# Order of two waits in each step of a recurrence, and three pieces of side work moved between steps

## The chip, the cores and the metric

The kernel runs on one core of one Trainium2 chip. The metric is the device time of one execution in microseconds; the median of three runs stands below. A core has TensorE (PE; its weight loads are shown as PEld), VectorE (DVE), ScalarE (ACT), GpSimd (POOL) and SyncE (SP), each with an instruction queue of its own. They wait for each other on semaphores.

## The reference

Input x has 16 sequences of 128 time steps and 128 channels. Two layers are added to it in turn. The first is a low-rank conditioned projection with a gelu, followed by a feed-forward block with ternary weights; all time steps are independent there. The second is a gated recurrence along the time axis, followed by a mixture of 32 small experts of which each token takes the one with the largest router logit:

```
Z = sigmoid(xz + H @ Whz.T + bhz)
R = sigmoid(xr + H @ Whr.T + bhr)
H_tilda = tanh(xh + R * H @ Whh.T + bhh)
H_new = Z * H + (1.0 - Z) * H_tilda
Y = H_new @ Whq.T + bhq
```

`R * H @ Whh.T` is `(R * H) @ Whh.T`. The recurrence runs 128 times in sequence, for all 16 sequences at once.

## The kernel before

Channels lie on the 128 partitions and tokens along the free axis. The span starts with about 24 us of setup: loads, the first layer's projection with `weff` (made by VectorE at L579 from TensorE's products of L924), the ternary weights, and the first feed-forward chunk. Then come K = 8 stages (k = 0 to 7) of 16 steps each (t = 0 to 15). "Step 5 of the fourth stage" below is k = 3, t = 5. A stage runs three things interleaved: the recurrence of its own 16 time steps, the feed-forward block of the next stage's tokens (`feed`, not in the last stage) and the experts of the previous stage's tokens (`experts`, not in the first).

Matrix operands are split into two float16 parts, a high one and a low one (`rh_p`, `zh_p`, `m_p`; index 0 and 1), and a product is three short matmuls (`product`, L914 to L919, 16 columns each). H_new is never formed for the products: z*h (`zh_p`) and (1-z)*candidate (`m_p`) enter as separate sums.

One step, by engine:

- TensorE (L996 to L1012) adds the products with `zh_p` and `m_p` to the banks of r and z; the last of them waits for `m_lo`. Then come side products (L1014 to L1042), then the candidate's products (L1047 to L1053), which wait for `rh_hi`, `keep_made` and, for the last, `rh_lo`; then more side products (L1055 to L1073).
- ScalarE makes r (`r_sb`, L394), z (L398) and 1-z (`keep`, L399), does side work, makes the candidate (`cand`, L419), and does side work again.
- VectorE makes rh's high half (L706), rh (L707), zh's high half (L709), the low half of rh (L711), zh (L713), its low half (L715), does side work (L718 to L735), then after the candidate m's high half (L738), m (L739), its low half (L741) and the new h (`hist`, L743), and side work again.

The order on each engine is the order of the code; nothing reorders it. A wait is written as `wait_ge` ahead of the instruction. Where two waits precede one instruction, the program gets a separate semaphore instruction for one of them.

Names of the side work that the change touches: `turn_masks` (L843) transposes the router's penalties on TensorE into the bank that ScalarE copies at L328 and L331 into `mask`; L331 signals `masks_made`. `ffn_out` (L799) adds two products of 256 columns for the next stage, each j behind `ffn_lo` (VectorE's `hid_lo`, L472). `expert_bias2` (L862) waits for `masks_made` and opens the experts' output bank with three products of 256 columns with `b2part`, the experts' second bias in three bfloat16 parts on partitions 64 to 95. `first_early` (L642) makes these parts on VectorE during the first stage; `x1_low` (L459) makes a low half there in steps 7 and 8. `expert_offset` (L855) adds the masks to an expert's hidden bank with one product of 256 columns between the candidate's products, at `HIDDEN_AT` (t = 6 to 13) and `LAST_HIDDEN_AT` (t = 4 to 7, 9 to 12 of the last stage). `project` adds such a product in the same place at t = 14 and 15.

Of the kernel before, what the change touches and what calls it, by code (L numbers as in the profile page):

```python
# [31 lines left out]
NF = FF // C  # L32
# [31 lines left out]
def build(nc, xT, xsT, vT, early, vectors, ffn, gru, gate_bias, consts, expand, router,  # L64
          w1, w2, bias1, bias2, outT):
    ctx = ExitStack()
    with ctx:
# [6 lines left out]
        def sem(name):  # L74
            return ctx.enter_context(nc.semaphore(name))
# [139 lines left out]
        r_made, z_made, keep_made, cand_made, h_made = (sem(n) for n in  # L215
            ("r_made", "z_made", "keep_made", "cand_made", "h_made"))
# [227 lines left out]
        def _(dve):  # L444
# [197 lines left out]
            def first_early(t):  # L642
                if t == 1:
                    dve.wait_ge(router_in, 16)
                    nc.vector.tensor_copy(router_hi[:], router_sb[:, 0, :]).then_inc(router_hi_made, 1)
                if t == 2:
                    dve.wait_ge(router_hi_made, 1)
                    nc.vector.tensor_tensor(router_lo[:], router_sb[:, 0, :], router_hi[:],
                                            ALU.subtract).then_inc(router_lo_made, 1)
                if t == 3:  # L650
                    nc.vector.tensor_copy(ident[:], const_sb[:, 0:128]).then_inc(ident_made, 1)
                if t == 4:
                    dve.wait_ge(b2_in, 16)
                    nc.vector.tensor_copy(b2part[MASK_ROWS, 0, :], b2_sb[MASK_ROWS, :]).then_inc(b2_step, 1)
                if t == 5:
                    dve.wait_ge(b2_step, 1)
                    nc.vector.tensor_tensor(b2res[MASK_ROWS, 0, :], b2_sb[MASK_ROWS, :],
                                            b2part[MASK_ROWS, 0, :], ALU.subtract).then_inc(b2_step, 1)
                if t == 6:
                    dve.wait_ge(b2_step, 2)  # L660
                    nc.vector.tensor_copy(b2part[MASK_ROWS, 1, :], b2res[MASK_ROWS, 0, :]).then_inc(b2_step, 1)
                if t == 11:
                    dve.wait_ge(b2_step, 3)
                    nc.vector.tensor_tensor(b2res[MASK_ROWS, 1, :], b2res[MASK_ROWS, 0, :], b2part[MASK_ROWS, 1, :], ALU.subtract).then_inc(b2_step, 1)
                if t == 12:
                    dve.wait_ge(b2_step, 4)
                    nc.vector.tensor_copy(b2part[MASK_ROWS, 2, :], b2res[MASK_ROWS, 1, :]).then_inc(b2_step, 1)
                if t == 13:
                    dve.wait_ge(b1_step, 1)
                    nc.vector.tensor_tensor(b1res[:, 0, :], b1_sb[:], b1part[:, 0, :], ALU.subtract).then_inc(b1_step, 1)  # L670
                if t == 14:
                    dve.wait_ge(b1_step, 2)
                    nc.vector.tensor_copy(b1part[:, 1, :], b1res[:, 0, :]).then_inc(b1_step, 1)
                if t == 15:
                    dve.wait_ge(b1_step, 4)
                    nc.vector.tensor_copy(b1part[:, 2, :], b1res[:, 1, :]).then_inc(b1_step, 1)
# [19 lines left out]
            for k in range(K):  # L696
                par, experts, feed, last = k % 2, k > 0, k < K - 1, k == K - 1
                hidden_at = LAST_HIDDEN_AT if last else HIDDEN_AT
                for t in range(STEPS):
                    p, q = t % 2, (t + 1) % 2  # L700
                    h_old, h_new = hist_col(par, t - 1), hist_col(par, t)
                    step = k * STEPS + t

                    dve.wait_ge(r_made, step + 1)
                    dve.wait_ge(h_made, step + 1)
                    nc.vector.tensor_tensor(rh_p[:, p, 0, :], r_sb[:, p, :], h_old, ALU.mult).then_inc(rh_hi, 1)  # L706
                    nc.vector.tensor_tensor(rh[:, p, :], r_sb[:, p, :], h_old, ALU.mult).then_inc(rh_full, 1)  # L707
                    dve.wait_ge(z_made, step + 1)
# [21 lines left out]
                    if k == 0:  # L730
                        first_early(t)
# [48 lines left out]
        def _(pe):  # L780
# [18 lines left out]
            def ffn_out(n, j):  # L799
                w = wq16[:, 1, j * 128:(j + 1) * 128]  # L800
                if j == 0 and n >= 3:
                    pe.wait_ge(res_made, n - 2)
                pe.wait_ge(ffn_lo, (n - 1) * NF + j + 1)
                mm(O_bank[:, 0:N], w, hid_hi[:, j, :], start=(j == 0), stop=False)  # L804
                i = mm(O_bank[:, 0:N], w, hid_lo[:, j, :], start=False, stop=(j == NF - 1))
                if j == NF - 1:
                    i.then_inc(ffn_out_mm, 1)
# [26 lines left out]
            def router_logits(q):  # L834
                pe.wait_ge(y_lo_made, q + 1)
                for i in range(2):
                    out, tok = L_bank[:, N + i * E:N + (i + 1) * E], slice(i * 128, (i + 1) * 128)
                    mm(out, y_lo[:, tok], router_hi[:], start=True, stop=False)
                    mm(out, y_hi[:, tok], router_hi[:], start=False, stop=False)
                    ins = mm(out, y_hi[:, tok], router_lo[:], start=False, stop=True)  # L840
                ins.then_inc(logit_mm, 1)

            def turn_masks(q):  # L843
                pe.wait_ge(pen_made, 2 * q + 2)
                for i in range(2):
                    ins = nc.tensor.transpose(maskT_ps[:, i * 128:(i + 1) * 128], pen[:, i, :], ident[:])
                ins.then_inc(turn_mm, 1)
# [42 lines left out]
            def last_hidden(h, c):  # L890

                if h == 1 and c % 2 == 0:
                    pe.wait_ge(last_lo, c // 2 + 1)
                out = last_hid_bank[c // 2][:, (c % 2) * 128:(c % 2 + 1) * 128]
                block_c = slice(c * 128, (c + 1) * 128)
                three(out, w1_hi[:, block_c], w1_lo[:, block_c], y_last_hi[:, h, :], y_last_lo[:, h, :],
                      False, start=True)
                if c == 0:
                    pe.wait_ge(last_masks, 2 * h + 2)
                mm(out, expand_off[:, block_c], mask_last[:, h, :], start=False, stop=True).then_inc(last_hid_mm, 1)  # L900
# [82 lines left out]
            for k in range(K):  # L983
                par, experts, feed, last = k % 2, k > 0, k < K - 1, k == K - 1
# [5 lines left out]
                for t in range(STEPS):  # L990
                    q = t % 2
                    step = k * STEPS + t
# [23 lines left out]
                        whq(k - 1, 1)  # L1016
                    if experts and t == 1:
                        router_logits(k - 1)
                    if experts and t == (3 if last else 5):
                        turn_masks(k - 1)  # L1020
                    if feed and 2 <= t < 2 + NF:
                        ffn_out(k + 1, t - 2)
                    if k == 1 and t == 6:
                        pe.wait_ge(b1_rows, 48)
                        pe.wait_ge(pen_ones, 2)
# [15 lines left out]
                    if last and 13 <= t:  # L1041
                        last_hidden(0, [0, 1, 3][t - 13])  # L1042

                    pe.wait_ge(rh_hi, step + 1)
                    pe.wait_ge(keep_made, step + 1)
                    c_out = ZH_bank[par][:, N + t * B:N + (t + 1) * B]
                    product(c_out, 2, rh_p[:, q, 0, :])  # L1047
                    if experts and t in hidden_at:
# [8 lines left out]
                    if feed and t == 4:  # L1057
                        for gate in range(GATES):
                            project_bias(1 - par, gate)
                    if experts and t == (4 if last else 6):  # L1060
                        expert_bias2(k - 1)
                    if experts and t - 1 in hidden_at:
                        expert_out(k - 1, hidden_at.index(t - 1))
# [70 lines left out]
```

## Time and profile before

| what | value |
|---|---|
| median of three runs | 287.98 us (287.57 to 288.27) |
| the profiled execution | 288.27 us, span 286.5 us |
| TensorE matmul busy | 243.9 us (85%) |
| VectorE busy | 235.2 us (82%) |
| ScalarE busy | 130.3 us (45%) |
| TensorE's mean granted clock | 0.78 of 2.4 GHz |
| chain that ended last | PE 53%, DVE 28%, ACT 12%, issue 6%, DMA 1% |

The span runs from the core's first instruction to its last. Busy shares count side work too. A timeline row gives start and duration in us, engine, line, operation, output<-input and shape; a bracket gives the idle time before it and what released it. Matmuls are pipelined: their durations overlap, and the distance between two starts tells what one occupies. "EVENT_SEMAPHORE" is a separate wait instruction. TensorE's clock is either 1.2 or 2.4 GHz.

### The profile page before, as it was taken

The page shows a single profiled execution, that of the slowest core. Times are in us where ns is not written, and L with a number is a line of the kernel's source. Part 1 is how long each engine was busy: PE and PEld are TensorE (multiplying, and loading weights), DVE is VectorE, ACT ScalarE, POOL GpSimd, SP SyncE. Part 2 cuts the span into 40 slices and gives each one's busy share as a digit, 9 for nine tenths or more (in the row PEclk, how much of TensorE's full clock was granted, in tenths as well). Part 3 has the DMA queues.
Part 4 walks back from the last instruction along what each step waited for, and adds up shares of the span by engine and source line. Part 5 has one row for each costly group of instructions (what it writes and reads, how often), then busy time and mean ns, then how long its engine had stood idle before and what let it go on. Part 6 is the DMA issues. An engine that isn't in the chain of part 4 may idle for free.

```text
span 286.5 us, 8339 instructions
## 1 busy us (share of the span) xinstructions
PE 243.9 (85%) x2834; PEld 168.6 (59%) x2834; DVE 235.2 (82%) x1552; ACT 130.3 (45%) x695; POOL 14.5 (5%) x19
## 2 busy tenths in 40 slices
PE   5987865889988998889888998899888988699895
PEld 5964643566555665566565655566556556466674
DVE  5895899888988888898879898888889887878753
ACT  1164545355435644455336543564436533334332
POOL 2691000000000000000000000000000000000000
PEclk9999555555997579956998599958985699777769
DMA  6930000000000000000000000000000000000000
GB/s 157 360 130 3 1 2 1 2 1 3 2 1 22 0 3 2 18 5 2 0 3 21 0 5 0 22 2 0 3 22 0 3 0 3 21 1 3 0 21 18
DMA packets 3369, 6.20 MB, mean 22 GB/s; under 512 B 757, under 2 KB 2093, under 8 KB 3200
## 3 DMA queue, kind: packets, MB, share of 16 engines
q1 hardware_dynamic: 2480, 3.86, 4.2%
q10 hardware_dynamic: 768, 1.72, 1.8%
q8 instruction: 22, 0.36, 0.6%
q14 instruction: 19, 0.16, 0.2%
q0 software_dynamic: 80, 0.11, 0.1%
HBM read 4.63 MB, written 1.05 MB: 20 GB/s over the span
## 4 chain that ended last, share of the span: by engine, by line
PE 53%; DVE 28%; ACT 12%; issue 6%; DMA 1%
PE ZH L919 8%; PE R L919 7%; PE R L918 6%; DVE m_p L738 6%; ACT r_sb L394 6%; DVE rh_p L706 5%; ACT cand L419 4%; PE ZH L918 4%; PE O L804 3%; DVE rh_p L711 2%; PE F L859 2%; DVE zh_p L715 2%; DVE hid_lo L472 2%; PE O L867 2%; PE F L786 2%
## 5 line engine op out<-in xcount | busy, mean ns | idle before, releaser
L394 ACT ACTIVATE r_sb<-R 128x16 f32<-128x16 f32 x128 | 23.4, 183 | 70.7 <-PE R L919 70.7
L419 ACT ACTIVATE cand<-ZH 128x16 f32<-128x16 f32 x128 | 23.5, 183 | 59.5 <-PE ZH L919 58.9
L919 PE MATMUL R<-m_p,gru_hi 128*128 128x16 f16 x256 | 45.7, 179 | 0.0
L919 PE MATMUL ZH<-rh_p,gru_hi 128*128 128x16 f16 x256 | 43.4, 180 | 2.0
L919 PE MATMUL ZH<-m_p,gru_hi 128*128 128x16 f16 x256 | 41.7, 172 | 0.0
L918 PEld LDWEIGHTS ZH<-rh_p,gru_lo 128*128 128x128 f16 x128 | 13.0, 102 | 38.4 <-DVE rh_p L706 34.4
L919 PEld LDWEIGHTS ZH<-rh_p,gru_hi 128*128 128x128 f16 x256 | 26.6, 105 | 15.2 <-DVE rh_p L711 4.4
L918 PE MATMUL ZH<-rh_p,gru_lo 128*128 128x16 f16 x128 | 23.3, 182 | 14.1 <-DVE rh_p L706 5.5
L738 DVE TENSOR_TENSOR m_p<-keep,cand 128x16 f16<-128x16 f32 x128 | 22.2, 174 | 14.5 <-ACT cand L419 13.2
L706 DVE TENSOR_TENSOR rh_p<-r_sb,hist 128x16 f16<-128x16 f32 x128 | 22.4, 175 | 13.8 <-ACT r_sb L394 5.7
L918 PE MATMUL R<-m_p,gru_lo 128*128 128x16 f16 x128 | 23.7, 185 | 9.5 <-DVE m_p L738 1.6
L919 PEld LDWEIGHTS R<-m_p,gru_hi 128*128 128x128 f16 x256 | 26.1, 102 | 5.0
L918 PE MATMUL R<-zh_p,gru_lo 128*128 128x16 f16 x127 | 24.4, 192 | 2.1
L919 PEld LDWEIGHTS ZH<-m_p,gru_hi 128*128 128x128 f16 x256 | 25.9, 103 | 0.1
L741 DVE TENSOR_TENSOR m_p<-m,m_p 128x16 f16<-128x16 f32 x128 | 22.4, 175 | 4.4
L715 DVE TENSOR_TENSOR zh_p<-zh,zh_p 128x16 f16<-128x16 f32 x128 | 22.4, 175 | 4.4
L919 PE MATMUL R<-zh_p,gru_hi 128*128 128x16 f16 x254 | 25.1, 172 | 0.0
L919 PE MATMUL ZH<-zh_p,gru_hi 128*128 128x16 f16 x254 | 25.1, 171 | 0.0
L399 ACT ACTIVATE keep<-ZH 128x16 f32<-128x16 f32 x128 | 24.6, 192 | 0.0
L918 PEld LDWEIGHTS R<-m_p,gru_lo 128*128 128x128 f16 x128 | 12.7, 99 | 19.0 <-DVE m_p L738 17.2
L510 DVE SCALAR_TENSOR_TENSOR hid_lo<-F,hid_hi 128x256 f16<-128x256 f32 x56 | 23.4, 418 | 0.0
L398 ACT ACTIVATE z_sb<-ZH 128x16 f32<-128x16 f32 x128 | 22.8, 178 | 0.8 <-PE ZH L919 0.8
(243 smaller groups left out, 775.9 us busy)
## 6 DMA issues: line engine op xcount, KB each, us to landing
x_sb<-xT SPq DMA_DIRECT2D x4, 256.0 KB, 7.8
xs_sb<-xsT SPq DMA_DIRECT2D x1, 1024.0 KB, 10.9
outT<-res SPq DMA_DIRECT2D x7, 128.0 KB, 1.9
ffn_sb<-ffn ACTq DMA_DIRECT2D x1, 512.0 KB, 6.3
w_sb<-w ACTq DMA_DIRECT2D x1, 512.0 KB, 10.7
w_sb<-w SPq DMA_DIRECT2D x1, 512.0 KB, 10.2
gru_sb<-gru ACTq DMA_DIRECT2D x1, 448.0 KB, 9.2
expand_sb<-expand ACTq DMA_DIRECT2D x1, 128.0 KB, 9.6
```

The source lines that it names most:

```text
L394: nc.scalar.activation(r_sb[:, p, :], R_bank[par][:, t * B:(t + 1) * B], ACT.Sigmoid).then_inc(r_made, 1)
L398: nc.scalar.activation(z_sb[:, p, :], z_in, ACT.Sigmoid).then_inc(z_made, 1)
L399: nc.scalar.activation(keep[:, p, :], z_in, ACT.Sigmoid, scale=-1.0).then_inc(keep_made, 1)
L419: nc.scalar.activation(cand[:, p, :], ZH_bank[par][:, N + t * B:N + (t + 1) * B], ACT.Tanh).then_inc(cand_made, 1)
L510: nc.vector.scalar_tensor_tensor(out=hid_lo[:, c % 4, :], in0=F_bank[c % 2][:, 0:N], scalar=0.0, in1=hid_hi[:, c % 4, :], op0=ALU.max, op1 ...
L706: nc.vector.tensor_tensor(rh_p[:, p, 0, :], r_sb[:, p, :], h_old, ALU.mult).then_inc(rh_hi, 1)
L715: nc.vector.tensor_tensor(zh_p[:, q, 1, :], zh[:, q, :], zh_p[:, q, 0, :], ALU.subtract).then_inc(zh_lo, 1)
L738: nc.vector.tensor_tensor(m_p[:, q, 0, :], keep[:, p, :], cand[:, p, :], ALU.mult).then_inc(m_hi, 1)
L741: nc.vector.tensor_tensor(m_p[:, q, 1, :], m[:, q, :], m_p[:, q, 0, :], ALU.subtract).then_inc(m_lo, 1)
L804: mm(O_bank[:, 0:N], w, hid_hi[:, j, :], start=(j == 0), stop=False)
L918: mm(out, gru_lo[:, WHR + gate, :], part, start=False, stop=False, skip_group_check=True)
L919: return mm(out, gru_hi[:, WHR + gate, :], part, start=False, stop=low, skip_group_check=True)
```

## The change

Five edits, no operation added or removed:

- On VectorE, ahead of L706 in each step, the two waits change places in the code.
- On TensorE, ahead of the candidate's first product (L1047) in each step, the two waits change places in the code.
- `ffn_out` is issued ahead of `turn_masks`. Both fall together at t = 5 of the six stages k = 1 to 6.
- `expert_bias2` of the last stage is issued at t = 3 instead of t = 4.
- The second part of `b2part` is made at t = 8 of the first stage instead of t = 6.

```diff
-                if t == 6:
+                if t == 8:
                     dve.wait_ge(b2_step, 2)
                     nc.vector.tensor_copy(b2part[MASK_ROWS, 1, :], b2res[MASK_ROWS, 0, :]).then_inc(b2_step, 1)
...
+                    dve.wait_ge(h_made, step + 1)
                     dve.wait_ge(r_made, step + 1)
-                    dve.wait_ge(h_made, step + 1)
                     nc.vector.tensor_tensor(rh_p[:, p, 0, :], r_sb[:, p, :], h_old, ALU.mult).then_inc(rh_hi, 1)
...
+                    if feed and 2 <= t < 2 + NF:
+                        ffn_out(k + 1, t - 2)
                     if experts and t == (3 if last else 5):
                         turn_masks(k - 1)
-                    if feed and 2 <= t < 2 + NF:
-                        ffn_out(k + 1, t - 2)
...
+                    pe.wait_ge(keep_made, step + 1)
                     pe.wait_ge(rh_hi, step + 1)
-                    pe.wait_ge(keep_made, step + 1)
                     c_out = ZH_bank[par][:, N + t * B:N + (t + 1) * B]
...
-                    if experts and t == (4 if last else 6):
+                    if experts and t == (3 if last else 6):
                         expert_bias2(k - 1)
```

What stands on the engines follows, as the built programs have it. In brackets are the semaphores that a row waits for, those of a separate semaphore instruction ahead of it first.

VectorE, from the end of one step to the start of the next (second stage), before:

```order
L743 TENSOR_TENSOR hist<-zh,m 128x16
L510 SCALAR_TENSOR_TENSOR hid_lo<-F,hid_hi 128x256 [waits exp_hi]
L706 TENSOR_TENSOR rh_p<-r_sb,hist 128x16 [waits h_made,r_made]
L707 TENSOR_TENSOR rh<-r_sb,hist 128x16
L709 TENSOR_TENSOR zh_p<-z_sb,hist 128x16 [waits z_made]
```

and in the changed program:

```order
L743 TENSOR_TENSOR hist<-zh,m 128x16
L510 SCALAR_TENSOR_TENSOR hid_lo<-F,hid_hi 128x256 [waits exp_hi]
L706 TENSOR_TENSOR rh_p<-r_sb,hist 128x16 [waits r_made,h_made]
L707 TENSOR_TENSOR rh<-r_sb,hist 128x16
L709 TENSOR_TENSOR zh_p<-z_sb,hist 128x16 [waits z_made]
```

The semaphore of the separate instruction was `h_made` and is `r_made`; L706 itself carries the other. This is so in all 128 steps.

TensorE, step 5 of the second stage, from the last product for r to the end of the candidate's products, before:

```order
L919 MATMUL R<-m_p,gru_hi 128x16 [waits m_lo]
L919 MATMUL ZH<-m_p,gru_hi 128x16
L846 MATMUL L<-ident,pen 128x128 [waits pen_made]
L846 MATMUL L<-ident,pen 128x128
L804 MATMUL O<-hid_hi,wq 128x256 [waits ffn_lo]
L805 MATMUL O<-hid_lo,wq 128x256
L918 MATMUL ZH<-rh_p,gru_lo 128x16 [waits keep_made,rh_hi]
L919 MATMUL ZH<-rh_p,gru_hi 128x16
L919 MATMUL ZH<-rh_p,gru_hi 128x16 [waits rh_lo]
```

and in the changed program:

```order
L919 MATMUL R<-m_p,gru_hi 128x16 [waits m_lo]
L919 MATMUL ZH<-m_p,gru_hi 128x16
L804 MATMUL O<-hid_hi,wq 128x256 [waits ffn_lo]
L805 MATMUL O<-hid_lo,wq 128x256
L846 MATMUL L<-ident,pen 128x128 [waits pen_made]
L846 MATMUL L<-ident,pen 128x128
L918 MATMUL ZH<-rh_p,gru_lo 128x16 [waits rh_hi,keep_made]
L919 MATMUL ZH<-rh_p,gru_hi 128x16
L919 MATMUL ZH<-rh_p,gru_hi 128x16 [waits rh_lo]
```

The transposes (L846) now stand behind the two products of `ffn_out`, and the separate instruction ahead of L918 waits for `rh_hi` instead of `keep_made`, as in all 128 steps.

TensorE, last stage, from the end of step 3 into step 4, in the changed program; before, the row of L867 was not there but behind the candidate's products of step 4:

```order
L867 MATMUL O<-mask,b2part 128x256 [waits masks_made]
L867 MATMUL O<-mask,b2part 128x256 x2
L918 MATMUL R<-zh_p,gru_lo 128x16 [waits zh_lo]
L919 MATMUL R<-zh_p,gru_hi 128x16 x2
L918 MATMUL R<-m_p,gru_lo 128x16 [waits m_hi]
L919 MATMUL R<-m_p,gru_hi 128x16
L918 MATMUL ZH<-zh_p,gru_lo 128x16
L919 MATMUL ZH<-zh_p,gru_hi 128x16 x2
L918 MATMUL ZH<-m_p,gru_lo 128x16
L919 MATMUL ZH<-m_p,gru_hi 128x16
L919 MATMUL R<-m_p,gru_hi 128x16 [waits m_lo]
```

Three products of 256 columns and the wait for `masks_made` stand ahead of all products for r and z of step 4.

## Rows read from the trace of the kernel before

**Rows 1.** The page: TensorE's granted clock in 40 slices, tenths of 2.4 GHz.

```profile
PEclk9999555555997579956998599958985699777769
```

**Rows 2.** Waits view, whole span: us in total, times, longest us.

```profile
ACT r_sb L394 <- PE R L919: 70.7, 128, 1.0
```

**Rows 3.** Timeline, VectorE, 238.9 to 241.6: start us, us, engine, line, operation.

```profile
239.59 0.18 DVE L706 TENSOR_TENSOR rh_p<-r_sb,hist 128x16 f16<-128x16 f32 x1
239.89 0.17 DVE L711 TENSOR_TENSOR rh_p<-rh,rh_p 128x16 f16<-128x16 f32 x1
241.52 0.18 DVE L706 TENSOR_TENSOR rh_p<-r_sb,hist 128x16 f16<-128x16 f32 x1 [0.41 <-ACT r_sb L394]
```

**Rows 4.** Timeline of the same stretch, ScalarE.

```profile
241.30 0.18 ACT L394 ACTIVATE r_sb<-R 128x16 f32<-128x16 f32 x1 [0.78 <-PE R L919]
```

**Rows 5.** One line's instructions, 241.1 to 241.2: duration ns min/median/max, first, last start.

```profile
L705 DVEq EVENT_SEMAPHORE  x1: 21/21/21, 241.1 to 241.1; - x1
```

**Rows 6.** Timeline near the start: TensorE's matmuls for weff, then VectorE.

```profile
4.20 0.84 PE L924 MATMUL F<-v_sb 16*128 16x128 f32 x3
5.91 0.84 PE L924 MATMUL F<-v_sb 16*128 16x128 f32 x3
...
5.16 0.69 DVE L579 SCALAR_TENSOR_TENSOR weff<-F,wt_sb 128x512 f32<-128x512 f32 x1 [0.52 <-PE F L924]
6.79 0.69 DVE L579 SCALAR_TENSOR_TENSOR weff<-F,wt_sb 128x512 f32<-128x512 f32 x1 [0.93 <-PE F L924]
```

**Rows 7.** Timeline, a step at 1.2 GHz: ScalarE, VectorE, weight loads (PEld), TensorE.

```profile
99.95 0.19 ACT L399 ACTIVATE keep<-ZH 128x16 f32<-128x16 f32 x1
100.02 0.17 DVE L706 TENSOR_TENSOR rh_p<-r_sb,hist 128x16 f16<-128x16 f32 x1
100.25 0.10 PEld L918 LDWEIGHTS ZH<-rh_p,gru_lo 128*128 128x128 f16 x1 [0.29 <-DVE rh_p L706]
100.34 0.37 PE L859 MATMUL F<-mask,expand_off 128*128 128x256 bf16 x1
100.55 0.19 PE L919 MATMUL ZH<-rh_p,gru_hi 128*128 128x16 f16 x1
100.79 0.18 ACT L419 ACTIVATE cand<-ZH 128x16 f32<-128x16 f32 x1 [0.35 <-PE ZH L919]
```

**Rows 8.** Timeline, step 5 of the fourth stage: TensorE, then ScalarE.

```profile
129.10 0.39 PE L804 MATMUL O<-hid_hi,wq 128*128 128x256 f16 x1
129.29 0.42 PE L805 MATMUL O<-hid_lo,wq 128*128 128x256 f16 x1
129.50 0.22 PE L918 MATMUL ZH<-rh_p,gru_lo 128*128 128x16 f16 x1
...
129.16 0.36 ACT L328 COPY mask<-L 32x256 bf16<-32x256 bf16 x1
129.88 0.18 ACT L419 ACTIVATE cand<-ZH 128x16 f32<-128x16 f32 x1 [0.36 <-PE ZH L919]
```

**Rows 9.** Timeline, step 3 of the last stage and the next: ScalarE, TensorE.

```profile
250.38 0.37 ACT L331 ACTIVATE mask<-L 32x256 bf16<-32x256 bf16 x1
...
250.69 0.17 PE L918 MATMUL ZH<-zh_p,gru_lo 128*128 128x16 f16 x1
250.80 0.17 PE L919 MATMUL ZH<-m_p,gru_hi 128*128 128x16 f16 x1
250.91 0.19 PE L919 MATMUL R<-m_p,gru_hi 128*128 128x16 f16 x1
```

**Rows 10.** Timeline, VectorE, steps 6 and 8 of the first stage.

```profile
38.16 0.22 DVE L661 CAST b2part<-b2res 32x128 bf16<-32x128 f32 x1
38.41 0.17 DVE L738 TENSOR_TENSOR m_p<-keep,cand 128x16 f16<-128x16 f32 x1
...
42.02 0.29 DVE L462 TENSOR_TENSOR x_lo<-x,x_hi 128x128 f16<-128x128 f32 x1
42.31 0.17 DVE L738 TENSOR_TENSOR m_p<-keep,cand 128x16 f16<-128x16 f32 x1
```
## The prediction

> **What bounds the kernel now.** I read the page's clock line first [rows 1], then the timeline of single steps, then the semaphore instructions of the two lines that the change touches, and last the places of the moved instructions.
>
> The middle of the span is a recurrence of 128 steps, each a ring of short operations. ScalarE makes r (L394), VectorE multiplies it into rh (L706, L707) and takes its low half (L711), TensorE forms the candidate product, ScalarE takes its tanh (L419), VectorE makes m and its low half (L738, L741), and TensorE closes the ring with the product that r waits for. ScalarE waits for TensorE before each of the 128 activations of r [rows 2]. A step at the fast clock takes 1.93 us, from one L706 to the next [rows 3]. High busy shares mislead here: other work fills the waits of the ring, and what counts is the delay from one ring operation to the next.
>
> The delay that matters first is from the end of r to the start of rh. The activation starts at 241.30 and takes 0.18, and L706 starts at 241.52, so about 0.035 us (0.03 to 0.04) lie between [rows 3, 4].
>
> **What a second wait is.** L706 waits for r_made and h_made. The trace holds one separate semaphore instruction on VectorE for this, at L705; one of them starts at 241.1, before the activation of r has started at 241.30 [rows 4, 5]. So it waits for h_made, which is written last and comes early, and r_made is the wait that L706 itself carries. The order listings in the section on the change agree: of two waits the one written last goes to the separate instruction. In the new program L705 waits for r_made, which comes last, and L706 carries h_made, long there. TensorE likewise: its separate instruction at L1045 waits for keep_made now, and for rh_hi after.
>
> The Trainium skill says the like in "Perfetto Trace Analysis", section "Identifying Dependency Chains": an instruction that waits on several engines may get EventSemaphore instructions ahead of it.
>
> **VectorE's price, once per step.** The trace shows the same arrangement once with the late wait on the separate instruction. The first L579 has the wait for TensorE's matmul on L578: the group of matmuls ends at 5.04 and L579 starts at 5.16, 0.12 later. The second L579 carries the same wait itself: the matmuls end at 6.75 and it starts at 6.79, 0.04 later. The difference is 0.08 [rows 6]. The other engine agrees: from the end of keep (99.95 and 0.19) to the weight load behind L1045 (100.25) it is 0.11, while from the end of rh's high half (100.02 and 0.17) it is 0.06, so there the separate instruction, the later in effect, adds to the way of the wait [rows 7]. I take 0.084 a step for VectorE (0.12 less 0.035). As bounds, 0.05 is the 0.11 less the 0.06 just read, and 0.10 is the 0.08 with rounding on both ends. Everything in the ring behind L706 moves with it, rh's low half included. Two of 128 steps hide it: one in the last stage in which VectorE comes late from the router's maxima, one in which ScalarE's masks hold back the candidate. So 126 steps by 0.084 are **10.6 us**.
>
> **TensorE's price.** The first product of the candidate now starts behind L1045 with rh_hi on it: 0.11 after rh's high half instead of 0.06, 0.055 later. But the last product waits for rh's low half, which starts 0.30 after L706 (239.89 against 239.59) [rows 3], so there is room, unless a 256-column matmul lies between. At 1.2 GHz such a matmul streams for 0.21 (129.29 to 129.50) [rows 8], and from it to the last product, 100.34 to 100.55, there is just this 0.21 [rows 7]: the 0.055 is lost. At 2.4 GHz it needs half, 0.11, and 0.10 of room is left, more than the 0.055. The slow stretches of the clock line (5 is 1.2 GHz, 9 is 2.4) [rows 1] cover about 17 steps with such a matmul in that place: two in the first stage, two or so in each of the next six, four in the last, and one more at the second stage's slow start. 17 by 0.055 are **0.9 us**; 0 and 3 (all 56 such steps) are the bounds.
>
> **ffn_out ahead of turn_masks, six times.** At step 5 of six stages the two 256-column products wait for hid_lo and start at 129.10 and 129.29; the two mask transposes ran in the idle time before them. Now they stand behind: the second product ends streaming at 129.50, the transposes need 0.21 more, and the masks' copy on ScalarE (L328), which ran from 129.16 and sits ahead of the candidate there, can start some 0.2 after their end, near 129.92 [rows 8]. The 0.2 is the way from a product to ScalarE: 100.55 to 100.79, less its 0.03 of streaming [rows 7]. It holds ScalarE for its 0.36 if the candidate must wait for its end, and for less if the two overlap; I take 0.25, an estimate, so the candidate starts near 130.17. Without this it would be at 129.88 plus 0.084. That is 0.2 each, **1.2 us** in all; nothing if the clock were fast there, 0.34 each (2.0) if the copy must end first. I take 1.2, as this step falls into a slow stretch in all six [rows 1].
>
> **expert_bias2 one step earlier, once.** At step 3 of the last stage it waits for masks_made, which L331 gives at 250.75 (250.38 and 0.37). Three 256-column matmuls follow from 250.84 to 251.48 at 1.2 GHz. Queued behind them on TensorE are ten short products of the next step at 0.027 each (four in 0.11, from 250.69 to 250.80), then the one that r waits for: 251.75 instead of 250.91 [rows 9]. That is **0.8 us** (0.5 at 2.4 GHz). At step 4, where it stood, it lay in the wait for the candidate, so nothing comes back.
>
> **b2part's copy, once.** It leaves step 6 of the first stage, where it ran from 38.16 for 0.22 and held m to 38.41, and stands at step 8 behind x1's low half, which runs from 42.02 for 0.29 while m follows at 42.31 [rows 10]. If it starts after its neighbour ends and m after it, m is at 42.56: 0.25 lost there, 0.07 won at step 6, **0.2 us**. It lies on 32 partitions that start at 64. The Trainium skill, "VectorE: DVE Perf Modes", section "Two Vector instructions with no wait between them", says that an instruction which changes the starting quadrant starts only when every earlier one has finished; the gap of 0.03 between its end and m agrees. Had it overlapped its neighbours as others do by 0.08 at each side, the term would be near 0.
>
> **The sum.** 10.6 + 0.9 + 1.2 + 0.8 + 0.2 = 13.7. The profiled execution took 288.27 (span 286.5), 0.29 above the median of 287.98. So 302.0 against that execution, and **301.7 us** against the median.
>
> **The rivals.**
> - The separate instruction costs nothing. This is a reading of the waits as a mere reordering: both must be met, and the later one decides. Then only the moved work stays: 288.0 + 2.2 = 290.2. The rows named above for the price speak against it. The Trainium skill's page "VectorE: DVE Perf Modes", section "The DRAIN you can't avoid", has semaphores on vector instructions costing nothing extra; I read it as of signals, not of a late wait on an instruction of its own. Chance 0.06.
> - It costs only part of 0.084, as the engine's next instruction is decoded during the wait: 0.05 a step gives 6.3 instead of 10.6, so 297.4. Chance 0.05.
> - Faster: if the separate instruction took the wait written first, the swap would take r_made off it, in the ring between L394 and L706. That would win the 0.084 in 126 steps: 288.0 - 10.6 + 2.2 = 279.6. It decides from the point where L705's instruction ends after r and not before it; the row at 241.1 says before. Chance 0.03.
> - The clock. Steps get 4% longer with the same products, so TensorE is less dense, and it has run at 1.2 GHz in the sparse parts of each stage. If it no longer rises in the dense halves, some 50 more steps lose the 0.055 above: 2.8 more, 304.5, and something for every other product on the ring at half the clock. Against it: the dense steps at 1.2 GHz keep TensorE nearly full even at 2.05 us. Chance 0.06.
>
> The forecast has the remaining 0.80, between 298.3 and 304.5: the low end has the moved transposes hidden, no loss on TensorE, and the bias product at 2.4 GHz; the high end has the dearer values. The range goes up to 305.0 for some of the clock case. Not in it are the first three rivals, 0.14. About 0.2% is what a measurement of this kernel can tell from no change: faster 0.03, same 0.01, slower 0.96.
>
> **What would show it.** In the new profile L705's instruction starts about 0.04 after r ends, and L706 about 0.12 after it instead of 0.035, in nearly every step; a fast step lasts 2.01 and not 1.93; L1045's starts after rh's high half, and the weight load 0.11 after it. L419 at step 5 comes 0.2 further behind. In the last stage one step near 3 is longer by 0.8. I am wrong if L706 still follows r by 0.035, if L705's instruction precedes r, or if the clock line loses its fast stretches.

## The result and the profile after

| what | before | after |
|---|---|---|
| median | 288.12 us (4 runs) | 301.69 us (301.12 to 302.43, 4 runs) |
| ratio | | 1.046, 95% interval 1.0435 to 1.0485 |
| profiled execution, span | 288.27, 286.5 us | 301.44, 299.6 us |
| mean granted clock | 0.78 | 0.755 |

The changed kernel is slower by 4.6%. Its page, the parts that answer to what stands above: the clock line [rows 1], the share of the ending chain, and the group of the activation that forms r.

```profile
PEclk9999555555998579857996599756895589559859
...
PE 52%; DVE 27%; ACT 11%; issue 8%; DMA 1%; DVEq 1%
...
L394 ACT ACTIVATE r_sb<-R 128x16 f32<-128x16 f32 x128 | 23.6, 184 | 71.7 <-PE R L919 71.7
```

ScalarE still waits for TensorE before all 128 activations of r, for 71.7 us in all where it was 70.7 [rows 2], so the ring still bounds. "DVEq", VectorE's own sequencer, is new in the chain. Where the time went is seen at L706: the view of that one line, after and then before (duration min/median/max in ns, first and last start; then for what VectorE sat idle, in us and times).

```profile
L706 DVE TENSOR_TENSOR rh_p<-r_sb,hist x128: 154/176/177, 25.0 to 286.3; 128x16 f16<-128x16 f32 x128
...
  ACT r_sb L394: 15.5, 65
```

```profile
L706 DVE TENSOR_TENSOR rh_p<-r_sb,hist x128: 157/176/177, 24.7 to 273.3; 128x16 f16<-128x16 f32 x128
...
  ACT r_sb L394: 5.7, 13
```

The instruction lasts as long as before. From the first to the last it takes 261.4 us instead of 248.6, 12.8 more. So nearly all of the 13.2 us between the two profiled executions lie in the 127 steps, 0.1 each on average. One fast step of the changed kernel, as [rows 3, 4] had one of before: ScalarE and VectorE, then L705's and L1045's separate instructions, each by the view of its line.

```profile
252.59 0.18 ACT L394 ACTIVATE r_sb<-R 128x16 f32<-128x16 f32 x1 [0.78 <-PE R L919]
...
252.88 0.17 DVE L706 TENSOR_TENSOR rh_p<-r_sb,hist 128x16 f16<-128x16 f32 x1 [0.48 <-ACT r_sb L394]
...
253.17 0.10 PEld L918 LDWEIGHTS ZH<-rh_p,gru_lo 128*128 128x128 f16 x1 [0.53 <-ACT keep L399]
253.17 0.17 DVE L711 TENSOR_TENSOR rh_p<-rh,rh_p 128x16 f16<-128x16 f32 x1
```

```profile
L705 DVEq EVENT_SEMAPHORE  x1: 21/21/21, 252.8 to 252.8; - x1
```

```profile
L1045 PEldq EVENT_SEMAPHORE  x1: 51/51/51, 253.1 to 253.1; - x1
```

r ends at 252.77, L705's instruction comes at 252.8 (before: ahead of the activation, [rows 5]) and L706 at 252.88, 0.10 after r instead of 0.035. In nanoseconds of the trace, over all steps, the median is 103 instead of 33. The weight load comes 0.12 after rh's high half, median 115 instead of 58 ns. The median step at the fast clock lasts 1.996 us instead of 1.926. Two of the moved pieces, in the same manner. Step 5 of the fourth stage, the kernel after, TensorE and ScalarE [rows 8]:

```profile
134.37 0.42 PE L805 MATMUL O<-hid_lo,wq 128*128 128x256 f16 x1
...
134.58 0.42 PE L846 MATMUL L<-ident,pen 128*128 128x128 bf16 x2
...
134.79 0.22 PE L918 MATMUL ZH<-rh_p,gru_lo 128*128 128x16 f16 x1
...
135.04 0.36 ACT L328 COPY mask<-L 32x256 bf16<-32x256 bf16 x1 [0.72 <-PE L L846]
...
135.31 0.17 ACT L419 ACTIVATE cand<-ZH 128x16 f32<-128x16 f32 x1
```

The copy now starts 0.76 after L706 (134.28) instead of 0.04, and the candidate 1.03 after it instead of 0.76. And the end of step 3 of the last stage [rows 9]:

```profile
261.99 0.38 ACT L331 ACTIVATE mask<-L 32x256 bf16<-32x256 bf16 x1
...
262.42 0.82 PE L867 MATMUL O<-mask,b2part 128*128 128x256 bf16 x3 [0.68 <-ACT mask L331]
...
263.03 0.22 PE L918 MATMUL R<-zh_p,gru_lo 128*128 128x16 f16 x1
...
263.35 0.17 PE L919 MATMUL R<-m_p,gru_hi 128*128 128x16 f16 x1
```

From the start of L331 to the product that r waits for it is 1.36 us instead of 0.53, with the three products of L867 between.

### The profile page after: what moved, and what is told of

It reads as the page before. It is cut to its first block, busy times and chain, and to the rows that moved or that the text cites. A ratio compares the mean times of both kernels' runs of the same rounds, so it can differ in the third digit from the quotient of the medians.

```text
span 299.6 us, 8339 instructions
## 1 busy us (share of the span) xinstructions
PE 249.2 (83%) x2834; PEld 171.3 (57%) x2834; DVE 234.4 (78%) x1552; ACT 130.4 (44%) x695; POOL 14.8 (5%) x19
## 4 chain that ended last, share of the span: by engine, by line
PE 52%; DVE 27%; ACT 11%; issue 8%; DMA 1%; DVEq 1%
PE ZH L919 7%; PE R L919 6%; PE ZH L918 6%; DVE m_p L738 6%; PE R L918 5%; ACT r_sb L394 5%; DVE rh_p L706 5%; ACT cand L419 4%; PE F L859 2%; DVE zh_p L715 2%; PE O L804 2%; PE F L786 2%; DVE hid_lo L472 2%; PE F L788 2%; PE F L787 2%
## 5 line engine op out<-in xcount | busy, mean ns | idle before, releaser
L394 ACT ACTIVATE r_sb<-R 128x16 f32<-128x16 f32 x128 | 23.6, 184 | 71.7 <-PE R L919 71.7
L919 PE MATMUL ZH<-rh_p,gru_hi 128*128 128x16 f16 x256 | 45.5, 183 | 0.4
L918 PEld LDWEIGHTS ZH<-rh_p,gru_lo 128*128 128x128 f16 x128 | 13.1, 102 | 52.9 <-ACT keep L399 52.2
L918 PE MATMUL ZH<-rh_p,gru_lo 128*128 128x16 f16 x128 | 22.8, 178 | 22.7 <-DVE rh_p L706 22.0
L706 DVE TENSOR_TENSOR rh_p<-r_sb,hist 128x16 f16<-128x16 f32 x128 | 22.4, 175 | 23.7 <-ACT r_sb L394 15.5
L738 DVE TENSOR_TENSOR m_p<-keep,cand 128x16 f16<-128x16 f32 x128 | 22.2, 174 | 16.7 <-ACT cand L419 14.9
L918 PE MATMUL R<-m_p,gru_lo 128*128 128x16 f16 x128 | 23.6, 185 | 10.1 <-DVE m_p L738 3.5
L918 PE MATMUL R<-zh_p,gru_lo 128*128 128x16 f16 x127 | 24.6, 194 | 1.7
L918 PEld LDWEIGHTS R<-m_p,gru_lo 128*128 128x128 f16 x128 | 12.8, 100 | 19.0 <-DVE m_p L738 17.4
```

What stands on the lines that cost most here:

```text
L394: nc.scalar.activation(r_sb[:, p, :], R_bank[par][:, t * B:(t + 1) * B], ACT.Sigmoid).then_inc(r_made, 1)
L738: nc.vector.tensor_tensor(m_p[:, q, 0, :], keep[:, p, :], cand[:, p, :], ALU.mult).then_inc(m_hi, 1)
L918: mm(out, gru_lo[:, WHR + gate, :], part, start=False, stop=False, skip_group_check=True)
L919: return mm(out, gru_hi[:, WHR + gate, :], part, start=False, stop=low, skip_group_check=True)
```

## The experiments

Twelve kernels. "Recurrence" is the time from the first L706 (or its line) to the last in the profiled execution, less that of before (248.6 us). It leaves out setup, which differs by up to 2 us between executions, but not the clock, whose slow stretches begin and end at somewhat different steps in each execution. One step shows this most: the way from step 12 to 13 of the last stage is 2.32 us in the kernel before, where the clock is slow at its start, and 0.22 to 0.33 less in pe_waits, both_waits, act_early, act_late, copy_behind and the changed kernel, where it is fast.

| run | median us | ratio, 95% interval | recurrence |
|---|---|---|---|
| changed kernel | 301.69 | 1.046, 1.0435 to 1.0485 | +12.8 |
| dve_waits | 298.49 | 1.038, 1.0349 to 1.041 | +9.5 |
| pe_waits | 289.05 | 1.0045, 1.0025 to 1.0066 | +0.7 |
| both_waits | 298.77 | 1.0396, 1.0366 to 1.0425 | +10.9 |
| moves_only | 291.42 | 1.0128, 1.0102 to 1.0154 | +3.1 |
| act_late | 296.97 | 1.0287, 1.0269 to 1.0304 | +6.9 |
| act_early | 287.84 | 0.9989, 0.997 to 1.0008 | -0.2 |
| m_late | 311.17 | 1.078, 1.0757 to 1.0804 | +23.2 |
| copy_behind | 301.19 | 1.0435, 1.0407 to 1.0462 | +11.8 |
| shift10 | 301.16 | 1.0452, 1.0411 to 1.0492 | +13.1 |
| shift14 | 302.73 | 1.0487, 1.0436 to 1.0539 | +13.6 |
| before14 | 288.46 | 1.0003, 0.9981 to 1.0025 | -0.3 |
| best | 288.15 | 1.0001, 0.9981 to 1.0021 | -0.5 |

The median of before was 287.99 beside the first four, 288.56 beside the next four and 288.22 beside the last.

### Each part alone

**VectorE's swap**, in the kernel before:

```diff
-                    dve.wait_ge(r_made, step + 1)
                     dve.wait_ge(h_made, step + 1)
+                    dve.wait_ge(r_made, step + 1)
```

> The kernel before with VectorE's two waits at L706 in the other order, nothing else. Theory: the wait for r on the separate instruction costs 0.070 us in each step (103 ns from r's end to L706 in the changed kernel's trace, 33 ns before), 125 steps of which show it: 8.8 us, so 296.9 us, ratio 1.030. Rival (position of a wait costs nothing, the loss is in the moved work and the clock): 288.1. My own price in the prediction was 0.084, which would give 298.7.

298.49 us: the swap alone gives most of the loss, and the reading of a mere reordering (288.1) falls. It is 1.6 above the 296.9 expected. The four dearer steps below are 0.85 of this; another part lies outside the span from first to last instruction, which was 2.6 us short of the whole time in this kernel's runs and 1.8 in those of before (medians). Why is open. L706 starts 102 ns after r in the median step. The price of one step is 0.070, not 0.084; the two steps named in the prediction hide it and so do the first steps of the first two stages, and four steps are dearer by another 0.16 to 0.30, of which more below. 127 by 0.070 is 8.9; with 0.3 less for what is hidden, 0.85 more for the four and 0.1 for the rest it is the 9.5 of the recurrence.

**TensorE's swap**, in the kernel before:

```diff
-                    pe.wait_ge(rh_hi, step + 1)
                     pe.wait_ge(keep_made, step + 1)
+                    pe.wait_ge(rh_hi, step + 1)
```

> The kernel before with TensorE's two waits ahead of the candidate in the other order, nothing else. Theory: rh's high half reaches its weight load 0.115 us after its end instead of 0.057 in all 128 steps, but only steps at 1.2 GHz with a 256-column product between the candidate's products pass it on, about 17 to 20 steps by 0.06: 1.1 us, so 289.2. Rival (it costs as much per step as on VectorE): 128 by 0.058 = 7.4 us, 295.5. Other rival (nothing): 288.1.

289.05 us. The weight load comes 0.058 later in the median step, and 17 steps are longer, by 0.057 in the mean: those with a 256-column product among the candidate's products at the slow clock. In step 6 of the fourth stage of this kernel (TensorE, ScalarE):

```profile
131.97 0.37 PE L859 MATMUL F<-mask,expand_off 128*128 128x256 bf16 x1
...
132.14 0.22 PE L919 MATMUL ZH<-rh_p,gru_hi 128*128 128x16 f16 x1
...
132.42 0.18 ACT L419 ACTIVATE cand<-ZH 128x16 f32<-128x16 f32 x1 [0.40 <-PE ZH L919]
```

L706 of this step starts at 131.60; the 256 columns come 0.37 after it and the candidate 0.82 after it, where before it was 0.32 and 0.76. The other steps have room for it, as the prediction argued. The 17 make 0.97; the recurrence has only 0.7 because the step named above was 0.29 shorter by its clock.

**Both swaps, and the moves without them** (the diffs of the change, taken apart):

> Both swaps of waits, and none of the three moves. Theory: 8.8 and 1.1 and some tenths for more steps at 1.2 GHz, 10.3 us in all, so 298.4. The changed kernel is at 301.7, so the three moves make up the other 3.3 or less (2.6 by the steps' differences). Rival (position costs nothing): 288.1.

> The three moves with the waits in their old order. Theory: step 5 of six stages longer by 0.26 to 0.33 each (0.33 without the 0.07 that gave some room), expert_bias2 0.8 once, b2part's copy 0.2 net: 2.6 to 3.0 us, so 290.9. Rival (position of the waits costs nothing, everything is in the moves): 301.7.

Both came out near what was expected, 0.4 and 0.5 us above it. The parts do not quite add up: 10.88 and 3.05 make 13.9 in the recurrence, and the changed kernel has 12.8. Most of the missing 1.2 (0.87) lies in the six steps t = 5. With the old waits such a step grows by 0.32 to 0.33, and in the changed kernel by 0.33 too (0.37 in one), waits included: there the candidate stands behind L328, and the later start of rh's halves is covered by it.

### Is it the late wait on a separate instruction?

If so, it should cost the same on another engine, and nothing when the long-met wait is the separate one. To L394 of the kernel before, ScalarE's activation of r, comes a second wait for `vec_in`, which was met in the setup; written first it is carried by the activation, and `r_mm` goes to the separate instruction. The control has it written last.

```diff
+                    act.wait_ge(vec_in, 16)
                     act.wait_ge(r_mm, step + 1)
```

> The kernel before, with one more wait ahead of r's activation (L394) on ScalarE, for a semaphore that was met long ago, written first: so the late wait for TensorE sits on the separate instruction. Theory: what costs is that the last wait to be met is on the separate instruction, on any engine; ScalarE pays some 0.04 to 0.08 us in each of 128 steps, 5 to 10 us, so 293 to 298. Rival (special to VectorE's operands or to the semaphore h_made): 288.1.

```diff
                     act.wait_ge(r_mm, step + 1)
+                    act.wait_ge(vec_in, 16)
```

> Control to act_late: the same additional wait written last, so the separate instruction waits for what was met long ago and L394 carries the wait for TensorE. Theory (only a late separate wait costs): 288.1, no change. Rival (each additional separate instruction costs its own time in the queue, late or not): 128 by 0.02 to 0.05, 290.7 to 294.5.

Same number of instructions and waits, and 2.9% against nothing (an interval from -0.3 to +0.1%). From the page of each, act_late first, the group of the activation of r (busy us, mean ns, idle before it):

```profile
L395 ACT ACTIVATE r_sb<-R 128x16 f32<-128x16 f32 x128 | 23.4, 183 | 78.0 <-PE R L920 77.9
```

```profile
L395 ACT ACTIVATE r_sb<-R 128x16 f32<-128x16 f32 x128 | 23.6, 184 | 70.6 <-PE R L920 70.6
```

7.4 us more of waiting in 128 steps, 0.058 each; from the last product's start to r it is 282 ns in the median instead of 220 (control 221). One step of act_late, with the separate instruction of L394 by the view of its line:

```profile
267.24 0.18 PE L920 MATMUL R<-m_p,gru_hi 128*128 128x16 f16 x1
...
267.52 0.18 ACT L395 ACTIVATE r_sb<-R 128x16 f32<-128x16 f32 x1 [0.56 <-PE R L920]
```

```profile
L394 ACTq EVENT_SEMAPHORE  x1: 17/17/17, 267.5 to 267.5; - x1
```

Not all of the 8.4 us is this price. 127 steps by 0.061 are 7.7. A second cost comes once: ahead of the first r the program loads ScalarE's tables, and in act_late this load stands behind the separate wait and starts only when that is met. In the control it ran during the wait, from 21.65, and r came at 23.91. ScalarE, act_late:

```profile
25.15 1.28 ACT L395 ACT_TABLE_LOAD   x1 [2.33 <-PE R L920]
26.44 0.18 ACT L395 ACTIVATE r_sb<-R 128x16 f32<-128x16 f32 x1
```

The first r is 1.3 later by it and the rest of the first step 0.75 shorter, so it costs about 0.6. The recurrence column starts behind the first r and so counts only the 0.75 saved.

A second place on VectorE, in the changed kernel: the wait for the candidate ahead of m (L738).

```diff
+                    dve.wait_ge(vec_in, 16)
                     dve.wait_ge(cand_made, step + 1)
```

> The changed kernel with a second late separate wait on VectorE's ring: ahead of m's high half (L738) the wait for the candidate sits on a separate instruction, with a wait met long ago on L738 itself. Theory: the same 0.070 us again wherever the candidate decides when m starts, in about 110 of 128 steps: 7.7 us more than the changed kernel, 309.4. Rival (the loss at L706 comes from h_made being VectorE's own semaphore): 301.7.

The candidate to m: 102 ns instead of 33, 0.07 again, and a fast step lasts 2.067 us instead of 1.996. So the price belongs to the arrangement and not to L706. The time, 311.17, is 1.8 above the 309.4 expected: the recurrence is 10.4 longer than that of the changed kernel, and 2.3 of this come from eight steps with the effect described under the late low halves. This kernel has one instruction more in each step than the changed one, and no control with that wait met early was run on VectorE; the control is act_early, on ScalarE.

### The transposes behind `ffn_out`

In the changed kernel, ScalarE's copy L328 put behind the candidate at t = 5:

```diff
-                    if experts and t == (3 if last else 5):
+                    if experts and last and t == 3:
                         turned_penalties(k - 1)
...
                     if experts and t == (3 if last else 5):
+                        if not last:
+                            turned_penalties(k - 1)
                         turned_masks(k - 1)
```

> The changed kernel with the masks' first copy on ScalarE (L328) moved behind the candidate at step 5 of the six stages. Theory: of the 0.26 us that step 5 lost, the 0.18 that ScalarE's copy held back the candidate goes, and 0.09 of TensorE's own delay stays (620 against 528 ns to the last product): 1.1 us less, 300.6, if the masks are still in time for the next step. Rival (TensorE's queue alone causes the loss): 301.7.

The gain is 0.8 in the six steps and not 1.1, and 1.0 in the whole recurrence. The medians (301.19 and 301.69) have overlapping intervals; the steps show it. In the fourth stage:

```profile
134.90 0.20 PE L921 MATMUL ZH<-rh_p,gru_hi 128*128 128x16 f16 x2
...
135.14 0.18 ACT L419 ACTIVATE cand<-ZH 128x16 f32<-128x16 f32 x1 [0.78 <-PE ZH L921]
...
135.22 0.34 ACT L328 COPY mask<-L 32x256 bf16<-32x256 bf16 x1
```

Counting from L706 (134.32), the candidate is at 0.83 against 1.03 in the changed kernel and 0.76 in the kernel before. So of the 0.26 that such a step has beyond VectorE's 0.07, some 0.19 is L328 holding ScalarE, and 0.07 is TensorE itself, which runs the two transposes between `ffn_out` and the candidate's products. Four of the six steps gained 0.19, one 0.05 and one nothing: in those two rh's low half was late in any case.

### The late low halves

In all four kernels with VectorE's swap and otherwise the same instructions, the same four steps have rh's low half 0.46 to 0.60 us behind L706 instead of 0.29: 1.5, 2.9, 5.11 and 6.5 (stage from 0, then step). The very first step, late in nearly every kernel because z comes late there, is left out. Step 6.5 of the changed kernel, VectorE; L709 waits for nothing that the profile shows:

```profile
232.29 0.18 DVE L706 TENSOR_TENSOR rh_p<-r_sb,hist 128x16 f16<-128x16 f32 x1 [0.16 <-ACT r_sb L394]
232.38 0.17 DVE L707 TENSOR_TENSOR rh<-r_sb,hist 128x16 f32<-128x16 f32 x1
232.71 0.17 DVE L709 TENSOR_TENSOR zh_p<-z_sb,hist 128x16 f16<-128x16 f32 x1 [0.16 <-issue]
```

Numbered from 0 in VectorE's records, each of these four steps has a record 63 + 128n among the three behind L706, and no other step has. In m_late, which has one record more in each step, the steps with a late low half were others (2.6, 5.14, 6.7), and the numbers were again 63 + 128n. Three kernels tested this with memsets of an unused tile in idle time of VectorE's setup, ten or fourteen of them:

```diff
             effective_weights(0)
+            for j in range(7):
+                nc.vector.memset(pad[:, j:j + 1], 0.0)
             effective_weights(1)
...
             for i in range(1, len(PRE_GROUPS)):
+                if i == 2:
+                    for j in range(7):
+                        nc.vector.memset(pad[:, 7 + j:8 + j], 0.0)
                 pre_activations(i)
```

> The changed kernel with ten one-column memsets of a tile that nothing reads, put in idle time of VectorE's setup, so that every later VectorE instruction stands ten places further on. In the four kernels with VectorE's waits swapped the same four steps are longer by 0.16 to 0.3 us: the third instruction group behind L706 (rh's low half) starts 0.46 to 0.60 us after L706 instead of 0.29. Counted over VectorE's records, each such step holds the record 63, or a multiple of 128 beyond it, among the three behind L706. Theory: VectorE's instructions come in blocks of 128, and a block's start right behind the late separate wait is not hidden. With ten more ahead, no block starts there: no late low half after the first step, 0.2 to 0.4 us less than the changed kernel's 301.7, so near 301.4. Rival (it hangs on those steps' own work or on their time): steps 1.5, 2.9, 5.11 and 6.5 stay late and the time 301.7 to 301.9.

> As before with fourteen memsets. Theory: seven block starts now lie among the three records behind L706, in steps 1.4, 1.14, 2.8, 3.12, 4.6, 5.10 and 6.4 (first number the stage from 0, second the step), and those seven have the low half late by 0.13 to 0.3 us; 302.3 to 303.0. Rival: the four old steps stay late, 301.7 to 301.9.

> The kernel before with the same fourteen memsets, so with the block starts in the same seven places but r_made carried by L706 itself. Theory: VectorE's instruction queue reads past the block start while L706 waits for r, so nothing is late: 288.1. Rival (a block start behind L706 costs by itself, whichever wait is separate): the same seven steps late by 0.13 to 0.3 us each, near 289.4.

The low halves came out as named: none late in shift10, and in shift14 the seven named and no other, 0.46 to 0.60 behind L706. In before14, with the boundary in the same seven places but r's wait carried, none: 0.294 in each. Step 6.4 of shift14 and then of before14:

```profile
231.06 0.17 DVE L712 TENSOR_TENSOR rh_p<-r_sb,hist 128x16 f16<-128x16 f32 x1 [0.15 <-ACT r_sb L395]
231.15 0.17 DVE L713 TENSOR_TENSOR rh<-r_sb,hist 128x16 f32<-128x16 f32 x1
231.48 0.17 DVE L715 TENSOR_TENSOR zh_p<-z_sb,hist 128x16 f16<-128x16 f32 x1 [0.16 <-issue]
```

```profile
220.85 0.17 DVE L712 TENSOR_TENSOR rh_p<-r_sb,hist 128x16 f16<-128x16 f32 x1
220.94 0.17 DVE L713 TENSOR_TENSOR rh<-r_sb,hist 128x16 f32<-128x16 f32 x1
221.02 0.17 DVE L715 TENSOR_TENSOR zh_p<-z_sb,hist 128x16 f16<-128x16 f32 x1
```

The effect is wider than the low halves. When the record 63 + 128n is the one right behind the separate wait, that instruction itself is late. In shift10 this is record 1,599, L712 (L706 of the other kernels) in step 7.9: it starts 0.47 after r ends instead of 0.10, and the step before it is 0.43 longer than in the kernel before. ScalarE and VectorE:

```profile
273.38 0.18 ACT L395 ACTIVATE r_sb<-R 128x16 f32<-128x16 f32 x1 [0.78 <-PE R L925]
...
274.04 0.18 DVE L712 TENSOR_TENSOR rh_p<-r_sb,hist 128x16 f16<-128x16 f32 x1 [0.59 <-ACT r_sb L395]
```

So shift10 was not free of it. m_late has the same once at L706 (step 1.13, 0.47) and four times behind its wait ahead of m, where m or its low half is 0.31 to 0.41 late. ScalarE shows it too. Of its own records 63 + 128n in act_late, two are r right behind the separate wait, one is z and one 1-z; r starts 0.60 and 0.56 after the last product's start instead of 0.28, z 0.31 after r instead of 0.08, and 1-z 0.34 instead of 0.14. In act_early the same records are the same instructions, and none is late.

The medians of shift10 and shift14, 301.16 and 302.73, stand in the expected order, but their intervals overlap; the steps decide here, not the times. The DMA view of 231.9 to 232.6 in shift14 has one packet, of the kind "instruction", 8,192 bytes by the trace:

```profile
q14 instruction: 1, 0.01, 4.9%
```

In the changed kernel such a packet starts within 0.7 us of each of the 13 records 63 + 128n. The Trainium skill, "Vector Engine (DVE) Microarchitecture Reference", section "Instruction fetch and dispatch (NX sequencer)", gives 64 bytes for an instruction, and 8,192 are 128 of them. The packet comes near the record with either order of the waits, in the kernel before as well. That the sequencer, standing at the separate wait, cannot read ahead across the boundary, and otherwise does, fits all of this; the runs show when it is late and when not, not that mechanism itself.

### A move for the kernel before

In the changed kernel the way from step 12 to 13 of the last stage was shorter by 0.32. ScalarE's copies L369 and L370 hold the candidate there, for longest when the clock is slow, and it happened to be fast. In the kernel before, the copies were put behind the candidate:

```diff
-                    if last and t == 12:
-                        last_turned(0)
...
                         weight_high(t)
+                    if last and t == 12:
+                        last_turned(0)
```

> The kernel before with one move on ScalarE: the two copies of last_turned(0) at t = 12 of the last stage (L369, L370) stand behind the candidate instead of ahead of it. In the trace of before they hold the candidate at 1.2 GHz: L370 starts 0.85 us after L706 and the candidate 1.14 after it. In the changed kernel, whose clock happens to be at 2.4 GHz there, the candidate comes 0.75 after L706. Theory: 0.3 to 0.4 us less than before, near 287.7. Rival (the copies' reader on TensorE or the experts' output then waits for them, so that it comes back at the kernel's end): 288.1.

The step got shorter by 0.27 in the profiled execution, with the clock slow at its start as before, and the recurrence by 0.47. The ratio of 1.0001 does not show it: 0.3 us is below what its interval of 0.2% on each side resolves. No version here beats the kernel before by a measurable amount.

## Why the prediction was right, and where not

The forecast was 301.7 and the measurement 301.69, but the terms were not all right; errors of both signs cancelled, and a hit to 0.01 us is luck. Against the profiled execution the prediction had 302.0, and it took 301.44, 13.2 more than before:

| term | predicted | in the changed kernel's trace |
|---|---|---|
| VectorE's late wait | 10.6 | 8.7 (124 steps by 0.070) |
| TensorE's late wait | 0.9 (17 by 0.055) | 1.5 (25 by 0.06) |
| transposes behind `ffn_out` | 1.2 | 1.6 |
| bias product a step early | 0.8 | 0.81 |
| b2part's copy | 0.2 | 0.21 |
| low half late in 2.9 and 5.11 | none | 0.34 |
| step 7.12 at the fast clock | none | -0.39 |
| setup and tail | none | 0.4 |

**VectorE.** The bounds (0.05 to 0.10) held the value, but the term was mis-sized: 0.084 a step came from the first L579 [rows 6], a 512-column operation that reads PSUM and follows its separate instruction by 0.079. L706 follows its own by 0.066. The difference between late and early was read between two instructions that were not alike, and from rows rounded to 0.01. Why L579 follows its wait later is not shown. In the changed kernel three of the 127 steps hide it.

**TensorE.** 0.055 was right (0.058 in every step), and in which steps it shows too: in pe_waits 17 of them, the number predicted. The count itself was made with a slip: the steps that the prediction lists add up to 19, and there are 70 steps with such a product in all where it put 56. The count missed in the changed kernel, 25: its slow stretches reach over more steps with a 256-column product. All of these but one grow by 0.11 to 0.17 instead of 0.07. That longer steps move the clock's stretches is what the rival on the clock had in it, in a small size. Such steps at the slow clock number 18 to 20 in the profiled executions of the five kernels within 0.5% of before's time (it, pe_waits, act_early, before14, best) and 21 to 29 in the nine longer ones. 67 steps begin at the slow clock after, 64 before, and the fast stretches of the clock line are still there, so the rival itself (304.5) is out.

**The transposes.** The order of events was right: the copy behind the transposes, the candidate behind the copy's start and ahead of its end. The size was somewhat short: the copy came 0.76 behind L706, where the working had it at 0.71 (129.92 with L706 at 129.21), and held the candidate for 0.27, not 0.25. So 0.26 a step and not 0.2, and 0.30 in the second stage, whose low half was late besides. copy_behind adds that 0.07 of it would remain without the copy.

**The bias product** measured 0.81 where 0.8 was worked out. **b2part's copy** ran from 43.04 to 43.26 and m at 43.29, as worked out: it did not overlap its neighbours. After, VectorE in step 8 of the first stage [rows 10]:

```profile
42.73 0.28 DVE L462 TENSOR_TENSOR x_lo<-x,x_hi 128x128 f16<-128x128 f32 x1
43.04 0.22 DVE L661 CAST b2part<-b2res 32x128 bf16<-32x128 f32 x1
43.29 0.17 DVE L738 TENSOR_TENSOR m_p<-keep,cand 128x16 f16<-128x16 f32 x1
```

**The rivals.** "Costs nothing" (290.2) and "faster" (279.6) fell with dve_waits, act_late and L705's place in the trace. The rival of 0.05 a step (297.4) was nearly as far from the truth per step as the forecast, 0.020 against 0.014 off, and only the dearer other terms lifted the sum to 301.7. With 0.070 in the prediction's own sum it would have been 299.9 (126 by 0.014 is 1.8 less), still in the range. The lower end of that range, 298.3, does not follow from what was named for it: 288.0 + 10.6 + 0.5 + 0.2 is 299.3. And the bounds of VectorE's price, 0.05 to 0.10, went into neither end; alone they move the sum from 297.4 to 303.7.

The Trainium skill's "VectorE: DVE Perf Modes", section "The DRAIN you can't avoid", measured no extra cost when each copy on VectorE signals a semaphore and not only the last. That is about signals. For waits, act_early shows no cost of a second one that is met long before, on ScalarE; dve_waits, m_late and act_late show 0.06 to 0.07 where the late wait stands apart.

## What to carry to other kernels

Where an instruction on a dependency ring has two waits, see which of them the program gives to the separate semaphore instruction, here the one written last, and let that be the one met early: it costs nothing then, and 0.06 to 0.07 us a step otherwise, on three engines. The duration of the instruction does not show this and neither do busy shares; the gap from the end of the releaser to the start of the released instruction does, and it is best read between two places with the same operation. Side work that sits in a wait of the ring keeps its place only together with all that it triggers: moved behind two products, the transposes cost 0.07 us a step themselves, and the copy that they release held the candidate for 0.19 more.

## What was not expected of the hardware

- The price of the late wait is nearly one size: 70 ns at two places of VectorE, 58 ns before a weight load on TensorE, 61 ns on ScalarE.
- VectorE and ScalarE start an instruction 0.16 to 0.41 us late at every 128th record of their streams, where that record stands within three behind a separate late wait. Ten small instructions in VectorE's setup left one such place in the ring, four more than that made it seven.
- A load of ScalarE's tables that had run during a wait ran behind it when the wait went to a separate instruction, 1.28 us once.
- Two costs on the same step need not add: at t = 5 the copy's hold covers VectorE's wait and a late low half, so the parts sum to 13.9 us and the whole is 12.8.
